# Two DMA queues instead of one for the factor tiles of a recommender tower: x0's transfers move to ScalarE's queue

**Profile.** How to read it: one execution, slowest core, us unless ns; L and a number is a source line. 1 busy time by engine, 2 the same in 40 slices (tenths; PEclk the granted TensorE clock), 3 DMA queues, 4 the chain that set the end, 5 groups by cost and what they waited for, 6 DMA issues and landing times.

```text
span 432.6 us, 6050 instructions
## 1 busy us (share of the span) xinstructions
PE 372.6 (86%) x2372; PEld 162.8 (38%) x2372; DVE 257.9 (60%) x251; ACT 183.4 (42%) x284; POOL 249.7 (58%) x197
## 2 busy tenths in 40 slices
PE   2056795997399999899989999899999998999976
PEld 1023222231143435344423454353233543545446
DVE  1003057593675984684978946858788368566910
ACT  2004443441265554544554545544655455124232
POOL 5777788887787888887888888888500000000000
PEclk9999977999689999999999999999999999999998
DMA  9501788878887887688878777778776888886000
GB/s 157 105 7 15 178 189 190 191 175 200 187 193 178 194 185 188 162 191 190 203 173 202 186 177 179 185 175 201 186 183 159 209 181 207 177 199 139 2 0 3
DMA packets 32104, 69.20 MB, mean 160 GB/s; under 512 B 11516, under 2 KB 14844, under 8 KB 32076
## 3 DMA queue, kind: packets, MB, share of 16 engines
q1 hardware_dynamic: 25932, 67.23, 66.1%
q0 software_dynamic: 6144, 1.59, 3.4%
HBM read 63.02 MB, written 5.77 MB: 159 GB/s over the span
## 4 chain that ended last, share of the span: by engine, by line
PE 69%; POOL 18%; issue 7%; DMA 2%; DVE 1%; ACT 1%; ACTq 0%
PE ps L581 36%; POOL emb L261 18%; PE ps L570 7%; PE ps L642 5%; PE ps L560 5%; PE ps L618 5%; PE ps L652 4%; PE ps L629 3%; PE ps L600 2%; DMA emb<-in_tbl_dram,ids_sb 2%; PE ps L545 2%; PE ps L660 1%; DVE prod L470 1%; PE ps L589 1%; DMA ids_sb<-in_ids_dram 0%
## 5 line engine op out<-in xcount | busy, mean ns | idle before, releaser
L261 POOL DMA_INDIRECT emb<-in_tbl_dram,ids_sb x192 | 249.4, 1299 | 60.7 <-issue 58.1
L470 DVE TENSOR_TENSOR prod<-tb,ta 128x1024 f32<-128x1024 f32 x192 | 222.3, 1217 | 15.3 <-DMA ta<-x1d 11.7
L581 PE MATMUL ps<-prod,w 128*64 128x512 f32 x768 | 197.8, 616 | 2.8 <-DVE prod L470 2.5
L581 PEld LDWEIGHTS ps<-prod,w 128*64 128x64 f32 x768 | 46.4, 137 | 81.3 <-issue 61.8
L291 ACT ACTIVATE sq<-ps 100x1024 f32<-100x1024 f32 x48 | 48.9, 1023 | 45.7 <-PE ps L560 45.7
L570 PE MATMUL ps<-sq,w 100*64 100x512 f32 x192 | 50.2, 604 | 3.9 <-ACT sq L291 3.9
L316 ACT ACTIVATE bd<-ps,consts 128x384 f32<-128x384 f32 x64 | 33.9, 579 | 0.6 <-PE ps L589 0.5
L483 DVE TENSOR_REDUCE z2h<-ps 128x32 f32<-128x512 f32 x16 | 11.0, 690 | 38.5 <-ACT x L309 38.5
L667 PE MATMUL ps<-sel 128*128 128x452 bf16 x54 | 15.5, 453 | 18.5 <-POOL tick L260 18.5
L560 PE MATMUL ps<-xp,sel 72*100 72x512 bf16 x96 | 30.1, 399 | 0.8 <-ACT x0c L296 0.5
L453 DVE TENSOR_TENSOR rest<-emb,parts 128x384 f32<-128x384 f32 x8 | 6.5, 808 | 40.3 <-ACT parts L271 40.3
(11 more groups left out here) (44 smaller groups left out, 223.7 us busy)
## 6 DMA issues: line engine op xcount, KB each, us to landing
ta<-x1d SPq DMA_DIRECT2D x64, 512.0 KB, 7.0
tb<-x0d SPq DMA_DIRECT2D x48, 512.0 KB
x1d<-x1s SPq DMA_DIRECT2D x32, 128.0 KB
emb<-in_tbl_dram,ids_sb POOLq DMA_INDIRECT x192, 2.4
x0d<-x0c SPq DMA_DIRECT2D x16, 96.0 KB
w<-in_L_rec_W_dram SPq DMA_DIRECT2D x2, 384.0 KB, 8.4
wt<-in_W_top_dram SPq DMA_DIRECT2D x1, 512.0 KB, 6.0
w<-in_W_tiles_dram SPq DMA_DIRECT2D x1, 384.0 KB, 5.6
```

The lines of the kernel that those rows point to most:

```text
L261: pool.indirect_dma_start(emb[:, k % NEMB, f, :], None, t[f"tbl_{f}"], bass.IndirectOffsetOnAxis(ap=ids_sb[:, F * k + f:F * k + f + 1], ax ...
L470: nc.vector.tensor_tensor(prod[:, g % 2, j, :], tb[:, u % 3, j, :], ta[:, u % 2, i, :], ALU.mult).then_inc(multiplied, 1)
L581: ins = nc.tensor.matmul(ps[H * p:H * p + H, X2B + u % 2, :], w1[:, q, :], prod[:, g % 2, j, NH * p:NH * p + NH], start=q == 0, stop=q == ...
```

**Starting point.**

| | us |
|---|---|
| median of 3 runs (lowest, highest) | 444.31 (437.31, 445.37) |
| profiled execution, its own time | 434.41 |
| its span in the trace | 432.6 |
| TensorE busy, matmuls | 372.6 (86%) |
| VectorE busy | 257.9 (60%) |
| GpSimd busy | 249.7 (58%) |
| ScalarE busy | 183.4 (42%) |
| SyncE's, and all hardware queues' (q1) packets | 66.1% of 16 DMA engines' span |

**Computes.**

```python
e = jnp.stack([tbl_0[ids[:, 0]], ..., tbl_23[ids[:, 23]]], axis=1)      # 1024 x 24 x 16
Xk, outs = e, []
for W in (W0, W1, W2):                                                  # 64 channels each
    Wr = W.reshape(24, Xk.shape[1], 64)
    Xk = jnp.einsum('bfd,bhd,fho->bod', e, Xk, Wr)
    outs.append(Xk.sum(axis=2))
z = jnp.concatenate(outs, axis=1)
h = jnp.concatenate([z, dense_ctx], axis=1)
h = jnp.maximum(h @ W_top1 + b_top1, 0.0)
h = jnp.maximum(h @ W_top2 + b_top2, 0.0)
y = h @ W_top3
```

**Modification.** x0's store and its three tile loads leave SyncE's queue and are issued by ScalarE in ScalarE's own DMA queue, for units 1 to 15: the store after the unit's second square, the loads after the unit's copy of x1. ScalarE then also does the waits that go with them. x1's stores and tile loads stay with SyncE. For unit 0 SyncE still issues all, in another order: x0's store, the first tile of `tb`, x1's store, the first tile of `ta`, the other two of `tb`, the other three of `ta`; each `tb` tile of unit 0 has a semaphore of its own, and VectorE waits for it only at the product that reads it.

```diff
--- before.py
+++ after.py
@@ -145,6 +145,7 @@
         x1_stored = [sem(f"x1_stored_{n}") for n in range(2)]
         z1_reduced = sem("z1_reduced")
         a_loaded = [[sem(f"a_loaded_{n}_{i}") for i in range(NI)] for n in range(2)]
+        b0_loaded = [sem(f"b0_loaded_{j}") for j in range(NJ)]
         b_loaded = [sem(f"b_loaded_{n}") for n in range(3)]
         multiplied = sem("multiplied")
         contracted = sem("contracted")
@@ -221,16 +222,15 @@
             sp.dma_start(bt1[:, :], t["b_top1"].rearrange("(r c) -> r c", r=P)).then_inc(top_loaded, 16)
             sp.dma_start(bt2[:, :], t["b_top2"].rearrange("(r c) -> r c", r=P)).then_inc(top_loaded, 16)
 
+            def load_b0(j):
+                sp.dma_start(tb[:, 0, j, :], t["x0d"][0, FU * j:FU * j + FU, :].unsqueeze(0).to_broadcast([HU, FU, NT])
+                             ).then_inc(b0_loaded[j], 16)
+
+            sp.wait_ge(x0_copied, 1)
+            sp.dma_start(t["x0d"][0, :, :], x0c[:, :]).then_inc(x0_stored[0], 16)
+            sp.wait_ge(x0_stored[0], 16)
+            load_b0(0)
             for u in range(NU):
-                sp.wait_ge(x0_copied, u + 1)
-                sp.dma_start(t["x0d"][u, :, :], x0c[:, :]).then_inc(x0_stored[u % 2], 16)
-                sp.wait_ge(x0_stored[u % 2], 16 * (u // 2) + 16)
-                if u > 2:
-                    sp.wait_ge(multiplied, products(u - 3, NC - 1))
-                for j in range(NJ):
-                    sp.dma_start(tb[:, u % 3, j, :],
-                                 t["x0d"][u, FU * j:FU * j + FU, :].unsqueeze(0).to_broadcast([HU, FU, NT])
-                                 ).then_inc(b_loaded[u % 3], 16)
                 sp.wait_ge(x1_copied, u + 1)
                 for p in range(2):
                     sp.dma_start(t["x1d"][u, :, NH * p:NH * p + NH], x1s[H * p:H * p + H, u % 2, :]
@@ -242,6 +242,9 @@
                     sp.dma_start(ta[:, u % 2, i, :],
                                  t["x1d"][u, HU * i:HU * i + HU, :].unsqueeze(1).to_broadcast([HU, FU, NT])
                                  ).then_inc(a_loaded[u % 2][i], 16)
+                    if u == 0 and i == 0:
+                        load_b0(1)
+                        load_b0(2)
 
             sp.wait_ge(y_copied, len(BATCHES) + 1)
             sp.dma_start(out.rearrange("(s k) a -> s (k a)", k=NBLK), y[:, :]).then_inc(stored, 16)
@@ -295,6 +298,19 @@
                 act.wait_ge(x0_stored[(u - 1) % 2], 16 * ((u - 1) // 2) + 16)
                 nc.scalar.activation(x0c[:, :].rearrange("f (p n) -> f p n", p=2), ps[0:F, FB:FB + 2, :],
                                      ACT.Copy).then_inc(x0_copied, 1)
+
+            def store_x0(u):
+                act.wait_ge(x0_copied, u + 1)
+                nc.scalar.dma_start(t["x0d"][u, :, :], x0c[:, :]).then_inc(x0_stored[u % 2], 16)
+
+            def load_b(u):
+                act.wait_ge(x0_stored[u % 2], 16 * (u // 2) + 16)
+                if u > 2:
+                    act.wait_ge(multiplied, products(u - 3, NC - 1))
+                for j in range(NJ):
+                    nc.scalar.dma_start(tb[:, u % 3, j, :],
+                                        t["x0d"][u, FU * j:FU * j + FU, :].unsqueeze(0).to_broadcast([HU, FU, NT])
+                                        ).then_inc(b_loaded[u % 3], 16)
 
             def copy_x1(u):
                 act.wait_ge(summed, fills(u, NS - 1))
@@ -386,7 +402,10 @@
                 square(1, s)
                 if s == 0:
                     copy_x0(1)
+                if s == 1:
+                    store_x0(1)
             copy_x1(1)
+            load_b(1)
             for j in range(GRP):
                 build_bd(0, j)
 
@@ -414,11 +433,14 @@
                 for v in L1_AT:
                     if at == SUM_AT[v, NS - 1]:
                         copy_x1(v)
+                        load_b(v)
                     for s in range(NS):
                         if at == FILL_AT[v, s]:
                             square(v, s)
                             if s == 0:
                                 copy_x0(v)
+                            if s == 1:
+                                store_x0(v)
                 k, j = divmod(at - 5, 2 * NC)
                 if k > 0 and j < GRP:
                     build_bd(k, j)
@@ -462,9 +484,11 @@
             def multiply(u, i):
                 g = NI * u + i
                 dve.wait_ge(a_loaded[u % 2][i], 16 * (u // 2) + 16)
-                if i == 0:
-                    dve.wait_ge(b_loaded[u % 3], 16 * NJ * (u // 3 + 1))
+                if i == 0 and u > 0:
+                    dve.wait_ge(b_loaded[u % 3], 16 * NJ * (u // 3 + (1 if u % 3 else 0)))
                 for j in range(NJ):
+                    if g == 0:
+                        dve.wait_ge(b0_loaded[j], 16)
                     if g > 1:
                         dve.wait_ge(contracted, NJ * (g - 2) + j + 1)
                     nc.vector.tensor_tensor(prod[:, g % 2, j, :], tb[:, u % 3, j, :], ta[:, u % 2, i, :], ALU.mult
```

**Effect.** Change in run time: +0.83%.

The kernel took 440.50 us after the change (median of 20 runs, 438.31 to 444.01) against 437.62 us before (median of 20 runs, 435.32 to 445.37): a ratio of 1.0083, 95% interval 1.0057 to 1.0109, so 0.6 to 1.1% slower. The ratio compares the means of the fast runs, 437.02 and 440.66 us: five of the 20 runs before, all above 443 us, are in the slow state and left out, and with them it would be 1.0040. (The 444.31 us that the prediction started from was the median of three runs, two of which fell at the high end of the twenty.) The profiled execution after the change took 438.37 us, with a span of 436.5 us; the one before 434.41 us and 432.6 us.

The account below looks back on a forecast made before the run. The prediction took the start, up to about step 26, as bound by GpSimd's gathers; 444.3 - 1 - 1 + 1 gave about 443, shaded to 442 us, with 433 to 450 in 8 cases of 10.

Parts of the forecast that it names:

- -1, -1 and +1: Forecast's sum in us from 444.3: -1 for the landing, a second -1 not itemised, +1 for ScalarE's issuing.
- shaded to 442: Forecast lowered from about 443 us because the times before spread from 437 to 445.
- the landing: 7.09 us ahead of ScalarE's split of batch 2 at 110.90: gather 3 us sooner or as much later, put at -1.
- the new order of the first unit: Interleaving unit 0's tiles can remove 1.78 us before the first product; TensorE waited only 0.47 us for it.
- the start is bound by the gathers: Up to about step 26, GpSimd's gathers chain waits to 103.79 us, then a landing to batch 2's split at 110.90.
- VectorE's waits for ta are worth nothing: At the start, three waits for ta, 11.7 us in all: about none shortens the end, unless the landing does.
- step 26: About where the forecast ended the start on which the change acts; behind batch 2's split TensorE has hardly a wait.
- The strongest way to a slower end: Two queues fill the DMA engines over batches 1 and 2's gathers, each landing some 5 us later: about 453 us.
- ScalarE's issuing stays off the path, up to 1 us: ScalarE's loads and store, perhaps 2.3 us a unit, should stay off the path at 42% busy; up to 1 us lost.

**Why the prediction was wrong.**

The main cause of the measured loss of 0.8% (437.02 to 440.66 us, means of the compared runs) is the place in ScalarE's program from which unit 4's three tiles of x0 are now issued: behind its copy of x1, 3.45 us later than SyncE issued them (136.46 against 133.01 us). Their 1.5 MB then pass through the DMA engines while the last gathers of batch 3 are to land, and these land when that burst has drained: ScalarE's split of batch 3's fields into parts, its first step on them, comes at 146.73 instead of 143.43 us, VectorE and TensorE stand in program order behind it, and the loop stays 3.3 us behind. Shown from both sides: the old kernel with nothing but a wait that holds these loads back took 1.0100 of its time (interval 1.0019 to 1.0181), and the changed kernel with unit 4's tiles of x0 issued earlier and its tiles of x1 held until batch 3 had landed took 0.9984 (0.9942 to 1.0026).

The sum went from 444.3 us by -1, -1 and +1 to about 443, shaded to 442. That 442 lies 1.5 us from the measured median of 440.50, and inside 433 to 450, is luck: the start was the median of three runs and 6.7 us above that of twenty (437.62), and the change itself was forecast as some 2 us of gain and measured as 3.6 us of loss. Only one of the two -1 has a reason in the text, the landing; the new order of the first unit, the other candidate, gave nothing that can be measured (0.9982, 0.9926 to 1.0037).

- **That the start is bound by the gathers, and that VectorE's waits for ta are worth nothing: right.** The forecast said that the 11.7 us of waits could go without moving the end, since batch 2's split waits for its gathers. The waits fell to 7.7 us and the split of batch 2 stayed, 110.90 and 110.96 us.
- **Where the forecast stopped looking: the step that failed.** It took the start to end at step 26, with batch 2, and said that TensorE has hardly a wait behind it. In the trace of before, the split of batch 3 stood at 143.43 us after 0.62 us of idle time for its gathers, 1.6 us behind GpSimd's last issue. So it was on the edge: what made these gathers land later went straight into the end, 3.3 us of it. The forecast compared how much each engine waited, and not how little slack the next wait had.
- **The landing "can move either way", put at 1 us of gain: right in kind, wrong in place and sign.** The landing that sets the end moved by 3.3 us to the slow side, at batch 3. The strongest way to a slower end had named landings of batches 1 and 2, 5 us each. Batch 1's landing did take 6.3 us instead of 1.5, but its gathers had been issued 2.3 us earlier; its split came 2.5 us later, and that was absorbed by the wait for batch 2, whose split did not move.
- **ScalarE's issuing stays off the path, up to 1 us, as ScalarE is 42% busy: the order was left out.** With as many DMAs issued by ScalarE and only unit 4's bursts moved, no loss was left, so the time spent issuing does not add up over the units. But an issue in an engine's program order inherits that engine's waits: SyncE had issued the tiles as soon as x0's store had landed, and ScalarE 3.45 us later, behind its copy of x1. And what stands behind the issue waits for it: for unit 4 the three loads took ScalarE 1.96 us ahead of a copy that TensorE needed, and TensorE stood 1.94 us instead of 0.35. That stall lies ahead of the late split and under its 3.3 us; with the loads held back by SyncE instead there was no such stall, and the loss was there. What the stall would cost by itself was not tried.
- **The queue itself gave nothing.** x1's store had stood behind x0's tiles in one queue and now has a queue of its own ahead of ta. In the timeline of SyncE's queue before the change, the ta tiles of unit 2, which wait for that store, are issued 8.06 us after it (90.91 to 98.97 us); after the change, with the tb tiles in ScalarE's queue, 7.88 us after it:

```profile
91.41 1.12 SPq L236 DMA_DIRECT2D x1d<-x1s  x2
99.29 2.77 SPq L242 DMA_DIRECT2D ta<-x1d  x4
104.01 1.12 SPq L236 DMA_DIRECT2D x1d<-x1s  x2
117.27 2.50 SPq L242 DMA_DIRECT2D ta<-x1d  x4
```

For unit 3 the same step took 13.26 us (104.01 to 117.27), against 8.30 us before (112.54 to 120.84); ahead of that store 1.5 MB had been issued in the other queue (103.45 us) and 2 MB in its own (99.29 us). VectorE's longest wait for ta accordingly stayed, 6.55 us against 6.31. In both units the store looks to have landed only after the tiles that had been issued ahead of it. The Trainium skill, page "DMA: Bandwidth & Descriptors", section "Issuing engines are not separate DMA queues", says that transfers started by different engines run on the same 16 DMA engines, and that issuing from several saves only the issuing time; this trace agrees, with 7.88 against 8.06 us.

What stays open: the size of the loss differs between two sets of runs, 1.0083 in 20 runs and 1.0034 (0.9996 to 1.0071) in a second set of 12, while the kernel before itself spread by some 6 us there. The second trace of the changed kernel does not confirm the late landing: there TensorE, at a granted clock of 0.50 of full speed (1.2 of 2.4 GHz) from 142 to 148 us, held ScalarE up until 149.54 us, whenever the gathers landed. Whether the gathers wait for the tiles' packets to pass or only for their completion to be signalled was not tried.

**What to carry to other kernels.**

A transfer that waits for nothing of an engine should not be issued behind that engine's waits: moving it to another engine's queue also moves it in time, here by 3.45 us; and the issuing itself, here 1.96 us, should not stand ahead of work that another engine waits for. Before a change shifts large transfers, look in the trace for small transfers that are needed at once (gathers, stores that a load waits for) and how much slack each has, also behind the stage that seems to bind; the wait of 0.6 us here was an edge, not a reserve. A second queue did not let a small transfer overtake large ones that were issued earlier: x1's store took 7.88 us in a queue of its own and 8.06 us in one queue with them.

**What the runs showed of the hardware.**

Gathers of 128 rows of 64 bytes, issued by GpSimd in their own queue, were usable 1.4 us after the last issue with little else in flight (batch 0: 32.89 to 34.30 us), and 4.8 us after it when a burst of 1.5 MB from another queue was under way (batch 3 of the changed kernel, 141.95 to 146.73 us; 5.1 us in the old kernel with its loads held, 6.3 us at the changed kernel's batch 1, 63.85 to 70.14 us, with the DMA engines full). A store of x1 in its own queue took as long until its loads could be issued as behind the tiles in one queue, 7.88 against 8.06 us. Both look as if a transfer's completion came only when what had been issued before it, in whatever queue, had drained. The Trainium skill, page "DMA: Bandwidth & Descriptors", section "Queues, rings and completion order", states that a transfer's semaphore increment is a strongly ordered write that lands only after every earlier write from that DMA engine, across its queues; the numbers here agree with it, without showing that it is the mechanism.
